# The second FFN of a macaron block starts on the tiles of the first six groups, with the last group's router inside its steps

### What does this kernel compute?

```python
def ffn(x):                      # gate_w 8x128, w1 8x128x512, w2 8x512x128
    logits = einsum('bsd,ed->bse', x, gate_w) + gate_b + expert_bias
    top = argmax(logits, -1)
    out = 0
    for e in range(8):
        y = relu(x @ w1[e] + b1[e]) @ w2[e] + b2[e]
        out += where(top == e, y, 0)
    return out

x = x + 0.5 * ffn(layernorm(x))
x = x + attention(layernorm(x), context)   # 8 heads of 128, 512 keys in all, softmax, Wout, bout
x = x + 0.5 * ffn(layernorm(x))            # the same weights, routed anew
```

### What does the change do?

The first six groups together hold at least 24 - 7 = 17 whole blocks of 128 rows of one expert. While the last group is in attention, TensorE sums the counts of these six groups and VectorE makes, one link per attention unit, a table of 17 such blocks (`early_table`). The second FFN runs these 17 tiles first. The last group's router (`last_group`) and a second table for the other 22 tiles (`late_table`) run inside the first eleven steps of the FFN, in banks 0 and 1, which the steps use for the transposed rows. GpSimd's last sorts stand in steps 7 and 8, and its scatter of a tile is issued one step after the tile's addition. The loads of b1 and b2 are asked for separately, each when its memory is free. The filling of the region ends goes to SyncE alone. The diff, cut to its core:

```diff
@@ -240,6 +242,21 @@
+        EARLY_GROUP = NG - 3
+        EARLY = (EARLY_GROUP + 1) * G - (E - 1)
+        LATE = SLOTS - EARLY
+        ROW_STEP, STAT_STEP, LOGIT_STEP, RANK_STEP = 1, 2, 4, 6
+        EARLY_LINKS = 13
+        def router_bank(g, step=0):
+            return (step - 1) % 2 if g == NG - 1 else RANK_BANK
...
@@ -382,26 +398,32 @@
-            sp.wait_ge(pT_hi, UNITS)
-            sp.wait_ge(pT_lo, UNITS)
-            sp.wait_ge(av, UNITS)
-            load_biases(1)
-            fill_tails(sp, range(0, E, 2))
-            sp.wait_ge(routed, 2)
-            sp.wait_ge(tail_filled, 16 * (E + 1))
-            for k in range(2):
-                sp.wait_ge(sorted_rows[k], 16 * T // 2)
-
             def load(m):
-                if not live(m, 0):
-                    return
                 sp.dma_start(XS[:, m % R:m % R + 1, :], slot_tiles[:, ds(block_, 1), :])\
                     .then_inc(slot_in[m % R], 16)
-            tiles(load, 0)
+            sp.wait_ge(routed, 2)
+            for k in range(2):
+                sp.wait_ge(sorted_rows[k], 16 * G * (EARLY_GROUP + 1) // 2)
+            for m in range(R):
+                load(m)
+            sp.wait_ge(scores, UNITS)
+            sp.wait_ge(pT_ps, UNITS)
+            sp.dma_start(B1[:, :, :], b1.partition_broadcast(P)).then_inc(b1_in, 16)
+            sp.wait_ge(av, UNITS - G)
+            sp.dma_start(B2[:, :, :], b2.partition_broadcast(P)).then_inc(b2_in, 16)
+            fill_tails(sp, range(E))
+            for m in range(R, EARLY):
+                load(m)
+            sp.wait_ge(routed, 3)
+            sp.wait_ge(tail_filled, 16 * (E + 1))
+            for k in range(2):
+                sp.wait_ge(sorted_rows[k], 16 * T // 2)
+            for m in range(EARLY, SLOTS):
+                load(m)
...
@@ -522,21 +546,24 @@
             rounds(slot)
             for i in range(1, G):
                 sort_tile(NG - 2, i)
-            x2_power(NG - 1)
-            for i in range(G):
-                sort_tile(NG - 1, i)
             def step(m):
-                if live(m, 5):
-                    j = m - 5
-                    add_low(1, j)
+                if live(m, 5) and m - 5 < CLOSE:
+                    add_low(1, m - 5)
+                if live(m, 6):
+                    j = m - 6
                     wait_rows(pool, 1, j)
                     apart(pool, pool_passed)
                     pool.indirect_dma_start(
                         out_rows, bass.IndirectOffsetOnAxis(ap=XS[:, j % R, ID:ID + 1].bitcast(i32), axis=0),
                         XS[:, j % R, 0:D], None, bounds_check=N - 1, oob_is_err=False).then_inc(pool_moved[j % R], 16)
-
-            tiles(step, 5)
+                if m == STAT_STEP:
+                    x2_power(NG - 1)
+                if RANK_STEP < m <= RANK_STEP + G // 2:
+                    for i in range(2):
+                        sort_tile(NG - 1, 2 * (m - RANK_STEP - 1) + i)
+
+            tiles(step, 6)
...
@@ -666,6 +693,8 @@
+                    if r == 1 and m == STAT_STEP:
+                        x2T_evac(NG - 1)
...
@@ -673,8 +702,10 @@
                 if r == 1:
-                    fill_tails(act, range(1, E, 2))
+                    act.wait_ge(av, UNITS - G)
                 slot_norm(0)
+                if r == 1:
+                    o_evac(NG - 1)
                 tiles(step, 5)
...
@@ -894,17 +927,63 @@
+            def blocks(first, n, i, after_):
+                own = slice(first, first + n)
+                sel = SEL[:, 0:n, :]
+                if i == 0:
+                    link(v.tensor_tensor(sel, per_tile(ends, n), TIDX[:, 0:n].unsqueeze(2).to_broadcast([P, n, E]),
+                                         ALU.is_le), step, count)
+                elif i == 1:
+                    link(v.tensor_reduce(ETF[:, 0:n], sel, AX.X, ALU.add), step, count)
+                elif i == 2:
+                    link(v.tensor_scalar(ET[:, own], ETF[:, 0:n], float(E - 1), None, ALU.min), step, count)
+                elif i == 3:
+                    link(v.tensor_tensor(sel, sel, per_tile(spare, n), ALU.mult), step, count)
+                elif i == 4:
+                    link(v.tensor_reduce(ETF[:, 0:n], sel, AX.X, ALU.add), step, count)
+                else:
+                    v.scalar_tensor_tensor(out=TB[:, own], in0=ETF[:, 0:n], scalar=after_, in1=TIDX[:, 0:n],
+                                           op0=ALU.add, op1=ALU.add).then_inc(routed, 1)
+            def early_table(i):
+                step, count = table_step[1], table_count[1]
+                if i == 0:
+                    dve.wait_ge(total_ps, 2)
+                if i < 3:
+                    count_tiles(1, total_early, 0, i)
+                elif i == 3:
+                    ends_of(1)
+                elif i == 4:
+                    link(v.tensor_scalar(spare, tiles_of, -1.0, float(REGION), ALU.mult, ALU.add), step, count)
+                elif i < 11:
+                    blocks(0, EARLY, i - 5, CUT[:, 0:1])
+                elif i == 11:
+                    link(v.tensor_scalar(CUT[:, 1:1 + E], ends, float(EARLY), None, ALU.min), step, count)
+                elif i == 12:
+                    link(v.tensor_tensor(DONE[:, 0:E], CUT[:, 1:1 + E], CUT[:, 0:E], ALU.subtract), step, count)
+                else:
+                    link(v.tensor_tensor(starts, DONE[:, 1:1 + E], DONE[:, 0:E], ALU.subtract), step, count)
+            def late_table(i):
+                step, count = table_step[1], table_count[1]
+                if i == 0:
+                    dve.wait_ge(total_ps, 3)
+                    v.tensor_tensor(TAIL[:, :], total1, BASER[:, :], ALU.add).then_inc(tail_ready, 1)
+                if i < 3:
+                    count_tiles(1, total1, P - 1, i)
+                elif i == 3:
+                    link(v.tensor_tensor(tiles_of, tiles_of, DONE[:, 0:E], ALU.subtract), step, count)
+                elif i == 4:
+                    ends_of(1)
+                elif i == 5:
+                    link(v.tensor_scalar(spare, tiles_of, -1.0, float(REGION), ALU.mult, ALU.add), step, count)
+                elif i == 6:
+                    link(v.tensor_tensor(spare, spare, starts, ALU.add), step, count)
+                else:
+                    blocks(EARLY, LATE, i - 7, DONE[:, 0:1])
...
@@ -1015,6 +1094,8 @@
+                    if r == 1 and m == EARLY + 2:
+                        dve.wait_ge(routed, 3)
...
@@ -1058,13 +1141,37 @@
+            def last_group(m):
+                g = NG - 1
+                if m == ROW_STEP:
+                    for i in range(G):
+                        new_row(g, i)
+                if m == STAT_STEP:
+                    for i in range(G):
+                        x2_stats(g, i)
+                    x2_moments(g)
+                if m == LOGIT_STEP - 1:
+                    x2_shift_of(g)
+                if m == LOGIT_STEP:
+                    onehot(g, range(5))
+                if m == LOGIT_STEP + 1:
+                    onehot(g, range(5, 8))
+                if m == RANK_STEP:
+                    positions(g, range(3))
+                    late_table(0)
+                for k in range(4):
+                    if m == RANK_STEP + 1 + k:
+                        for i in range(1 + 3 * k, 4 + 3 * k):
+                            late_table(i)
...
@@ -1183,17 +1290,13 @@
+                for i in range(14):
+                    for g in after(n, 6 + i, 2):
+                        if g == EARLY_GROUP:
+                            early_table(i)
             rounds(slot)
-            for i in range(G):
-                new_row(NG - 1, i)
-            for i in range(G):
-                x2_stats(NG - 1, i)
-            x2_moments(NG - 1)
-            x2_shift_of(NG - 1)
-            onehot(NG - 1, range(8))
-            positions(NG - 1, range(3))
-            blocks_of_tiles()
+            dve.wait_ge(routed, 2)
             experts(1)
...
@@ -1271,6 +1374,10 @@
+                    if r == 1 and m == 5:
+                        pe.wait_ge(ranked, NG - 1)
+                    if r == 1 and m == EARLY + 1:
+                        pe.wait_ge(routed, 3)
@@ -1295,6 +1402,8 @@
+                    if r == 1:
+                        last_group(m)
@@ -1308,6 +1417,30 @@
...
+            def last_group(m):
+                g = NG - 1
+                if m == ROW_STEP + 1:
+                    pe.wait_ge(x2_ready, G * NG)
+                if m == STAT_STEP + 1:
+                    pe.wait_ge(x2T_kept, NG)
+                if m == LOGIT_STEP + 1:
+                    pe.wait_ge(onehot_step, 6 * g + 1)
+                if m == RANK_STEP + 1:
+                    pe.wait_ge(ranked, NG)
+                    pe.wait_ge(tail_ready, 1)
+                    pe.wait_ge(table_step[1], EARLY_LINKS + 1)
+                if m in (ROW_STEP, STAT_STEP, LOGIT_STEP, RANK_STEP):
+                    pe.wait_ge(s_xlo, SLOTS + m)
+                if m == ROW_STEP:
```

(83 more changed lines are left out.)

### Where does the old version spend its time?

One profiled execution on the slowest core, in us unless ns is written; L12 is line 12 of the kernel. 1 busy time (PEld: TensorE's weight loads), 2 busy tenths in 40 slices (PEclk: granted clock), 3 DMA queues, 4 the chain that ended last, 5 costly groups with the idle time before them and its releaser, 6 DMA issues.

```text
span 795.7 us, 15191 instructions
## 1 busy us (share of the span) xinstructions
PE 727.9 (91%) x4351; PEld 608.6 (76%) x4351; DVE 615.7 (77%) x1695; ACT 490.2 (62%) x1195; POOL 357.7 (45%) x484
## 2 busy tenths in 40 slices
PE   7944999979999999999999999999999997399992
PEld 5833899957888888888888888887887886299882
DVE  4697888878778788788787787787877775488882
ACT  2534566647767766767767767767766763166551
POOL 3144366614334346445445434534534534146663
PEclk9976799999999999999999999999999999599997
DMA  9535133220000000000000000000000002412110
GB/s 227 197 103 180 33 74 84 73 72 1 1 1 1 1 1 11 5 2 11 5 1 8 8 0 8 8 1 4 12 1 2 14 1 79 139 48 58 53 45 11
DMA packets 31505, 31.50 MB, mean 40 GB/s; under 512 B 5017, under 2 KB 26151, under 8 KB 31168
## 3 DMA queue, kind: packets, MB, share of 16 engines
q1 hardware_dynamic: 26128, 23.25, 9.9%
q0 software_dynamic: 3520, 6.40, 3.1%
q10 hardware_dynamic: 1776, 0.87, 0.5%
HBM read 20.96 MB, written 10.47 MB: 39 GB/s over the span
## 4 chain that ended last, share of the span: by engine, by line
PE 59%; DVE 20%; POOL 7%; issue 6%; DMA 2%; ACT 2%; DVEq 1%; POOLq 0%; ACTq 0%; SPq 0%
PE bank L1262 14%; PE bank L1263 13%; PE bank L1264 13%; PE bank L1424 12%; POOL out L535 4%; DVE hT_lo L1041 3%; DVE neg_max L1146 2%; DVE probsT_lo L1152 2%; DVE slot_rows L1033 2%; POOL slot_rows L475 2%; DVE slot_rows L1027 1%; DVE slot_rows L816 1%; DVE slot_xT_lo L1046 1%; DMA ctx<-in_L_attn_context 1%; PE bank L1219 1%
## 5 line engine op out<-in xcount | busy, mean ns | idle before, releaser
L512 POOL TENSOR_SCALAR probs<-probs,row_inv 128x512 f32<-128x512 f32 x256 | 178.7, 698 | 278.2 <-DVE row_inv L1157 277.1
L687 ACT ACTIVATE probs<-bank,neg_max 128x512 f32<-128x512 f32 x256 | 176.3, 689 | 147.4 <-DVE neg_max L1146 146.4
L1146 DVE TENSOR_REDUCE neg_max<-bank 128x1 f32<-128x512 f32 x256 | 176.6, 690 | 92.0 <-PE bank L1264 90.3
L1152 DVE TENSOR_TENSOR probsT_lo<-bank,probsT_hi 128x512 fp32r<-128x512 f32 x256 | 174.4, 681 | 2.1 <-ACT probsT_hi L696 2.0
L1424 PEld LDWEIGHTS bank<-ident,probs 128*128 128x128 f32 x1024 | 127.4, 140 | 36.1 <-issue 1.5
L1424 PE MATMUL bank<-ident,probs 128*128 128x128 f32 x1024 | 153.2, 272 | 0.5 <-DVE probsT_lo L1152 0.3
L696 ACT ACTIVATE probsT_hi<-bank 128x512 fp32r<-128x512 f32 x256 | 151.2, 590 | 2.1 <-PE bank L1424 2.1
L1262 PE MATMUL bank<-m_hi,xT_hi 128*128 128x512 f32 x256 | 124.7, 487 | 2.4 <-DVE xT_lo L1005 1.6
L1262 PE MATMUL bank<-probsT_hi,vw_hi 128*128 128x512 f32 x256 | 102.3, 399 | 3.7 <-DVE probsT_lo L1152 3.7
L1263 PE MATMUL bank<-m_lo,xT_hi 128*128 128x512 f32 x256 | 101.5, 397 | 0.0
L1264 PE MATMUL bank<-m_hi,xT_lo 128*128 128x512 f32 x256 | 101.4, 396 | 0.0
(11 more groups left out here) (206 smaller groups left out, 1249.6 us busy)
## 6 DMA issues: line engine op xcount, KB each, us to landing
w_raw<-in_L_ffn_w SPq DMA_DIRECT2D x16, 256.0 KB, 4.8
b<-in_L_ffn_b SPq DMA_DIRECT2D x2, 2048.0 KB, 8.0
x_packed<-slot_rows SPq DMA_DIRECT2D x39, 65.5 KB
slot_rows<-slots SPq DMA_DIRECT2D x39, 65.5 KB, 1.8
x_stats<-rows SPq DMA_DIRECT2D x4, 524.0 KB, 7.0
rows<-x_packed SPq DMA_DIRECT2D x8, 262.0 KB, 3.2
rows<-in_L_attn_x SPq DMA_DIRECT2D x4, 512.0 KB, 11.3
b<-in_L_ffn_b SPq DMA_DIRECT2D x2, 512.0 KB, 8.3
```

The lines of the kernel that those rows point to most:

```text
L512: pool.tensor_scalar(PR[:, u % 4, :], PR[:, u % 4, :], RI[:, u % 4:u % 4 + 1], 1.0, ALU.mult, ALU.mult).then_inc(normed, 1)
L687: act.activation(PR[:, n % 4, :], BK[n % 2][:, :], ACT.Exp, bias=NM[:, n % 4:n % 4 + 1], accum_out=SU[:, n % 4:n % 4 + 1]).then_inc(probs, 1)
L1146: v.tensor_reduce(NM[:, n % 4:n % 4 + 1], BK[n % 2][:, :], AX.X, ALU.max, negate=True)\
L1152: v.tensor_tensor(PTL[at], BK[2 + u % 2][:, :].rearrange("p (c q) -> p c q", c=KC), PTH[at].bitcast(fp32), ALU.subtract).then_inc(pT_lo, 1)
```

### How fast was the old version?

| | |
|---|---|
| measured time, median of 3 (lowest to highest) | 798.42 us (797.13 to 798.86) |
| the profiled execution: its own time, span | 797.5 us, 795.7 us |
| TensorE matmul busy | 727.9 us (91%) |
| VectorE busy | 615.7 us (77%) |
| ScalarE busy | 490.2 us (62%) |
| GpSimd busy | 357.7 us (45%) |
| TensorE busy tenths, slices 33 to 40 of 40 | 9 7 3 9 9 9 9 2 |
| granted TensorE clock, tenths, slices 33 to 40 | 9 9 5 9 9 9 9 7 |

### What was expected?

The prediction took a serial chain between attention and the second FFN to hold the kernel, with the bias reload ending last once it is cut: 798.4 - 15 + 7.5 - 2.6 = 788.3 us; forecast 788.5, range 784.5 to 793.5.

### Did it help?

Faster: a run takes 1.5% less time than it did.

The changed kernel takes 785.88 us (median; 784.92 to 786.43) against 798.38 us before: ratio 0.985, 95% interval 0.9836 to 0.9864, 12.5 us less. The profiled execution took 785.4 us, with a span of 783.6 us.

A forecast was written before the change was run, and what follows sets the result against it.

The forecast's parts named there:

- The start: Between attention and the second FFN: the bias reload ends last, and the first bias addition runs at about 678, 15 us earlier.
- The router and the table inside the steps: Second FFN's expert steps: router and table work on VectorE now stands between them and costs 7.5 us.
- The later scatter: GpSimd in the second FFN: scatter one step after its add no longer waits for it; 38 steps give 2.6 us back.
- The feared case: Router steps: TensorE, VectorE and GpSimd wait for each other, ten steps take 1.7 us more each, 805 us; slower given 0.04.

### Why was the prediction right?

The forecast was 788.5 us, in a range of 784.5 to 793.5; 785.88 us was measured. The main cause of the gain is in two parts of about equal size. First, the second FFN starts on tiles whose rows were sorted long before, so the last sorts, the table and the first tile load, 10.7 us between the router's end at 678.8 us and the first transpose at 689.5, leave the path; what is left of that, after the late table and the router are paid for inside the steps, is 6 to 7.5 us: with the scatter put back into its addition's step and all else of the change in place, the kernel took 791.86 us, 5.9 us less than the kernel before on the same chip, and by the ratio's centre (0.9906) 7.5. Second, GpSimd scatters a tile one step after its addition: this part alone, in the kernel before, took it from 797.78 to 791.59 us (ratio 0.9926, 0.9896 to 0.9956).

Point by point:

- *The start.* The forecast said that the bias load ends last there and that the first bias addition comes 15 us earlier. The mechanism was right: the chain that ended last runs through the second bias's load, for which VectorE waits 0.86 us. The addition came 17.7 us earlier. The second bias was asked for at 665.9 us, not near 668: the forecast counted four units of products back from attention's end, but TensorE pauses 0.7 us ahead of these four, so that in the kernel before the moment lies at 667.0, and attention itself ended 1.1 us earlier in that execution. The load then landed in 8.1 us instead of the 8.5 to 9.3 read before. Against this stand about 0.5 us for the register load ahead of the first bias addition, which the forecast left out.
- *The router and the table inside the steps.* 7.5 us were forecast, from VectorE's work alone; from tile 0 to tile 10 it took 11.2 us more than before. The term was undersized by what it left out. In the start's waits TensorE was busy only 1.5 of 3 us, and its granted clock fell to 0.50, that is 1.2 GHz, from about 678 to 688 us. There the steps of tiles 3 and 4 took 5.8 and 3.6 us. With 37 small products filling the waits the clock stayed at 1.00, tiles 0 to 10 took 3.1 us less, and the kernel 782.4 us. The remaining 8.1 us are close to the forecast's 7.5. The Trainium skill, "TensorE: Matmul & The Clock Gate", section "The HAM clock gate", says that the array's clock is either 1.2 or 2.4 GHz by how busy it has been of late; the granted 0.50 and 1.00 here agree.
- *What the router's place is worth.* The forecast charged the router's VectorE work in full wherever it stands. That was right for the kernels that ran: with the router run alone ahead of the FFN, early table and loads kept, the first bias addition came 6.1 us later, tile 10 1.4 us earlier, and the kernel took 784.16 us, no different within the intervals. So the interleaving, the most intricate part of the change, brought nothing measurable. Both kernels went through some of the first steps at half clock; what the place is worth with the clock kept up was not measured.
- *The late table.* Its steps take 2.9 to 3.6 us instead of 2.15, and the chain that ended last names VectorE alone there. An attempt to hide one register load in each step left the time where it was (785.59 us), but its extra waits took back part of what it saved, so it does not tell what the loads cost.
- *The later scatter.* 2.6 us were forecast, from the mean distance of 2.22 us over all 38 tiles. That mean hid two speeds: 2.15 for the first 17 and 2.32 for the last 20. GpSimd lost 0.88 us in every tile between an addition and the scatter waiting for it; for 17 tiles it only fell behind, and then it set the pace. From tile 10 to 38 the change gains 3.8 us, and 1.8 more after the last bias addition, where the scatters no longer lag. The term was half of what it measured, and the tail was missed.

The terms that were too small partly cancel: 2.7 and 3.0 us more gained, 3.7 more lost. That the forecast came within 2.6 us is thus in part luck, though the start, the router's work in the steps and the scatter each acted the way that it was forecast. The feared case, ten steps of waits between the engines costing 1.7 us each beyond the count, did not come: tiles 0 to 10 cost 3.7 us beyond it in all, 3.1 of them by the clock.

Left open: whether the 8.1 us are all VectorE's. With the clock kept up, 4.8 of them fall on tiles 4 to 9, where the table is made and where the chain that ended last names VectorE alone. Of the waits before that, one on another engine is seen, 0.96 us for ScalarE in tile 3's step. No run took VectorE's operations away.

### What carries over to other kernels?

A serial chain between two stages is best cut where other data is ready early; whether the small work in it then runs inside the next stage's steps or ahead of them may matter little if the engine that does it sets the step's pace (here both ways met the half clock, and neither was faster). Read the distance of a loop's turns tile by tile, not as a mean: two speeds in one loop say that an engine has fallen behind, and an in-order engine that adds and then waits for its own addition is cured by issuing the dependent operation one turn later. When a start is moved up, look at the granted clock in its first steps, since a pipeline filled in small pieces may run at half clock just where it is the bottleneck.

### What did the runs show of the hardware?

- A scatter on GpSimd that waits for the addition just ahead of it on the same engine started 0.88 us after that addition's end, against 0.35 to 0.43 us when it waits for an older one.
- The clock stayed at 1.00 through a stretch in which TensorE was busy 1.47 of 3 us and fell to 0.50 at about 678.1 us, inside a pause of 1.3 us that began near that stretch's end; it came back at about 688.4 us, where TensorE had had no pause since 678.8.
- Adding 37 products that nobody reads made the kernel about 3 us faster (785.88 to 782.4 us by the medians, 2.9 us by each kernel's gain over the kernel before in its own series).
- A second wait, already met, between two small operations on VectorE moved them from 0.20 to 0.27 and 0.31 us apart.
